# Strip attentions: the norm's steps spread over slots, and opening products placed before the score products

## The edit

The statistics of the next batch's norm, which were four instructions in one slot with the aggregation behind them, and the four normed rows, which were in one slot too, are given one slot each: four slots of statistics, one for the variance, one free, four for the rows. The constants of the slots are set to fit, and the feed-forward part moves with them. On TensorE the products that open a lane's transposed scores (with the waits for their bank and for the maxima's strip) are issued ahead of the slot's score products, and the closing products behind them. The buffer of the softmax's reciprocals gets a second half.

```diff
--- before.py
+++ after.py
@@ -197,12 +197,13 @@
         self.xT_filled = c.counter("xT_filled", KD)
         self.xT_ready = c.counter("xT_ready", KD)
 
-    def moments(self, dve, turn, batch=None, twice=False):
+    def stats(self, dve, turn, batch, t):
+        nc = self.c.nc
+        nc.vector.bn_stats(self.c.stats[:, t, :], self.c.x_cols(batch, t * D, D)).then_inc(self.stats_done.sem, 1)
+
+    def variance(self, dve, turn, twice=False):
 
         c, nc = self.c, self.c.nc
-        batch = turn if batch is None else batch
-        for t in range(NT):
-            nc.vector.bn_stats(c.stats[:, t, :], c.x_cols(batch, t * D, D)).then_inc(self.stats_done.sem, 1)
         dve.wait_ge(self.stats_done.sem, self.stats_done.at(turn, NT))
         nc.vector.memset(c.wait_mark[:, :], 0.0)
         for t in range(NT):
@@ -211,13 +212,21 @@
         grow, floor = (1.0 + LN_EPS, LN_EPS * LN_EPS) if twice else (1.0, LN_EPS)
         nc.vector.tensor_scalar(c.var_eps[:, :], c.mean_var[:, :, 1], grow, floor, ALU.mult, ALU.add).then_inc(self.var_ready.sem, 1)
 
-    def rows(self, dve, turn, batch=None):
+    def moments(self, dve, turn):
+        for t in range(NT):
+            self.stats(dve, turn, turn, t)
+        self.variance(dve, turn)
+
+    def row(self, dve, turn, batch, t):
         c, nc = self.c, self.c.nc
-        batch = turn if batch is None else batch
-        dve.wait_ge(self.rstd_ready.sem, self.rstd_ready.at(turn, 1))
+        if t == 0:
+            dve.wait_ge(self.rstd_ready.sem, self.rstd_ready.at(turn, 1))
+        nc.vector.tensor_scalar(c.xn[:, t, :], c.x_cols(batch, t * D, D), c.mean_var[:, t, 0:1], c.rstd[:, t:t + 1],
+                                ALU.subtract, ALU.mult).then_inc(self.xn_ready.sem, 1)
+
+    def rows(self, dve, turn):
         for t in range(NT):
-            nc.vector.tensor_scalar(c.xn[:, t, :], c.x_cols(batch, t * D, D), c.mean_var[:, t, 0:1], c.rstd[:, t:t + 1],
-                                    ALU.subtract, ALU.mult).then_inc(self.xn_ready.sem, 1)
+            self.row(dve, turn, turn, t)
 
     def pool(self, pool, turn):
         c = self.c
@@ -1429,9 +1438,9 @@
         return b * per_batch * LANES
 
     fed = kind != "rope"
-    MOMENTS, NORMED, FIRST_T, PROJECT = {"rope": (-44, -42, -38, -34), "differential": (-60, -57, -52, -48),
-                                         "splat": (-90, -87, -82, -78)}[kind]
-    FED_MOMENTS, FED_NORMED, FED_T, FED_Y = (MOMENTS - at for at in ((19, 16, 11, 7) if kind == "splat" else (18, 15, 10, 6)))
+    MOMENTS, NORMED, FIRST_T, PROJECT = {"rope": (-50, -40, -38, -34), "differential": (-66, -56, -52, -48),
+                                         "splat": (-96, -86, -82, -78)}[kind]
+    FED_MOMENTS, FED_NORMED, FED_T, FED_Y = (MOMENTS - at for at in ((19, 9, 9, 5) if kind == "splat" else (18, 8, 8, 4)))
     START = FED_MOMENTS if fed else MOMENTS
     ARGUED, BENT = -62, -40
     SUMMED_LAG = 4
@@ -1541,7 +1550,7 @@
         added = sb("added", [P, len(S_BANKS), T])
         pT = sb("pT", [P, 2, HG, LIVE])
         ovT = sb("ovT", [P, 2, T])
-        row_inv = sb("row_inv", [P, NT, HG])
+        row_inv = sb("row_inv", [P, 2, NT, HG])
         if fed:
             ffn_w = sb("ffn_w", [P, KD, D])
             ffn_bias = sb("ffn_bias", [1, 2 * D])
@@ -1796,7 +1805,7 @@
                                             keys[rows, 0:(i + 1) * P], start=True, stop=True)
                 last.then_inc(s_filled.sem, 1)
 
-            def shifted_scores(lane):
+            def open_shifted(lane):
 
                 u, lane_kind, j = unit_of(lane)
                 b, g, m = group_of(u)
@@ -1805,19 +1814,23 @@
                 if lane >= len(E_BANKS):
                     after(pe, exp_done, lane - len(E_BANKS) + 1)
                 rows = slice(STRIP * j, STRIP * (j + 1))
-                s = b * NG + g
                 bank = c.bank[:, E_BANKS[lane % len(E_BANKS)], :]
-                for i, at in () if selected else KEY_LANES[lane_kind]:
-                    for part in range(NT):
+                for i, at in KEY_LANES[lane_kind]:
+                    for part in range(0 if selected else NT):
                         first = at + part * STRIP
                         nc.tensor.matmul(bank[:, first:first + STRIP], future[rows, part, :], eye[rows, :],
                                          start=(at == 0 and part == 0), stop=False, skip_group_check=True)
-                queries = top_strip[:, s % 2, :]
-                if kind == "splat":
-                    for i, at in KEY_LANES[lane_kind]:
-                        nc.tensor.matmul(bank[:, at:at + T - i * P], minus[rows, m, :], queries[rows, i * P:T],
+                    if kind == "splat":
+                        nc.tensor.matmul(bank[:, at:at + T - i * P], minus[rows, m, :], top_strip[rows, (b * NG + g) % 2, i * P:T],
                                          start=(at == 0), stop=False, skip_group_check=True)
-                    queries = queries_of(m, s)
+
+            def shifted_scores(lane):
+                u, lane_kind, j = unit_of(lane)
+                b, g, m = group_of(u)
+                rows = slice(STRIP * j, STRIP * (j + 1))
+                s = b * NG + g
+                bank = c.bank[:, E_BANKS[lane % len(E_BANKS)], :]
+                queries = queries_of(m, s) if kind == "splat" else top_strip[:, s % 2, :]
                 keys = strip["k2" if m and kind == "differential" else "k"][:, s % 3, :]
                 for i, at in KEY_LANES[lane_kind]:
                     last = nc.tensor.matmul(bank[:, at:at + T - i * P], keys[rows, i * P:(i + 1) * P],
@@ -1852,6 +1865,8 @@
                     if make_masks:
                         after(pe, eye_ready, 1)
                         after(pe, future_loaded, future_loaded.per)
+                if 0 <= slot - E_LAG < lanes:
+                    open_shifted(slot - E_LAG)
                 if 0 <= slot < lanes:
                     scores(slot)
                 if 0 <= slot - E_LAG < lanes:
@@ -2156,11 +2171,11 @@
 
                 g, m = divmod(part, maps)
                 rows = bank.rearrange("p (t h d) -> p t h d", t=NT, d=STRIP)
-                link(nc.vector.reciprocal(row_inv[:, :, :], rows[:, :, :, DH1]))
+                link(nc.vector.reciprocal(row_inv[:, part % 2, :, :], rows[:, :, :, DH1]))
                 if two and (m or kind == "splat"):
                     factor = small[:, 3 + (not m):4 + (not m)] if kind == "splat" else small[:, 5:6]
-                    link(nc.vector.tensor_scalar(row_inv[:, :, :], row_inv[:, :, :], factor, None, ALU.mult))
-                scale = row_inv[:, :, :].rearrange("p t (h a) -> p t h a", a=1).broadcast_to([P, NT, HG, DH1])
+                    link(nc.vector.tensor_scalar(row_inv[:, part % 2, :, :], row_inv[:, part % 2, :, :], factor, None, ALU.mult))
+                scale = row_inv[:, part % 2, :, :].rearrange("p t (h a) -> p t h a", a=1).broadcast_to([P, NT, HG, DH1])
                 target = second[:, :, :, :] if m else group_rows(b, g)
                 if m and (b or g):
                     after(dve, combined, b * NG + g)
@@ -2181,27 +2196,25 @@
                 if 0 <= slot < lanes:
                     maxima(slot)
                 for b in range(B):
-                    if fed and slot == batch_slot(b) + FED_MOMENTS:
-                        norm.moments(dve, turn_of(b, True), b, twice=True)
-                    if fed and slot == batch_slot(b) + FED_NORMED:
-                        if b:
+                    for feeding, first, reads in (((True, FED_MOMENTS, None),) if fed else ()) + ((False, MOMENTS, "fy"),):
+                        turn, at = turn_of(b, feeding), slot - batch_slot(b) - first
+                        if at == 0 and reads and fed:
+                            wait_drained(dve, reads, b, 1)
+                        if 0 <= at < NT:
+                            norm.stats(dve, turn, b, at)
+                        if at == NT:
+                            norm.variance(dve, turn, feeding)
+                        if at == NT + 2 and fed and not feeding:
+                            after(dve, m_filled, number["fT", b, KD - 1] + 1)
+                        elif at == NT + 2 and b:
                             after(dve, m_filled, number["xT", b - 1, KD - 1] + 1)
-                        norm.rows(dve, turn_of(b, True), b)
-                    if slot == batch_slot(b) + MOMENTS:
-                        if fed:
-                            wait_drained(dve, "fy", b, 1)
-                        norm.moments(dve, turn_of(b, False), b)
-                    if slot == batch_slot(b) + NORMED:
-                        if fed:
-                            after(dve, m_filled, number["fT", b, KD - 1] + 1)
-                        elif b:
-                            after(dve, m_filled, number["xT", b - 1, KD - 1] + 1)
-                        norm.rows(dve, turn_of(b, False), b)
-                if fed and first_of(FED_MOMENTS):
```

(11 more changed lines are left out.)

## The program it belongs to

```python
def reference(...):
    x = x + _L0_attn_a_ref(_layernorm(x), ...)      # "big": 16 heads of 128
    x = x + _L0_ffn_ref(_layernorm(x), ...)         # fed into the next stage
    x = x + _L0_attn_b_ref(_layernorm(x), ...)      # "differential" strips, two softmax maps
    x = x + _L0_ffn_ref(_layernorm(x), ...)
    x = x + _L1_attn_a_ref(_layernorm(x), ...)      # "splat" strips, plain map and one with splat features
    x = x + _L1_ffn_ref(_layernorm(x), ...)         # "moe"
    x = x + _L1_attn_b_ref(_layernorm(x), ...)      # "rope" strips, one map
    x = x + _L1_ffn_ref(_layernorm(x), ...)
    return x
# one softmax map of a strip stage, per head:
    scores = einsum('bhtd,bhsd->bhts', q, k)        # causal mask, softmax
    attn = einsum('bhts,bhsd->bhtd', probs, v)
```

## Where the time went without the edit

| | |
|---|---|
| median of 3 runs | 3639.68 us (3628.57 to 3642.79) |
| profiled execution, its own time | 3637.93 us |
| its span | 3636.3 us |
| mean granted TensorE clock | 0.955 of full speed |
| TensorE matmul busy | 3445.1 us (95%) |
| VectorE busy | 1742.8 us (48%) |
| ScalarE busy | 1105.8 us (30%) |
| GpSimd busy | 418.2 us (11%) |

### Its profile

The page is one execution under the profiler, slowest core; times in us unless marked ns, Lnnn a source line. Parts: engine busy times, 40 slices in busy tenths (PEclk is TensorE's granted clock), DMA queues, the critical chain, the costliest instruction groups (busy, mean ns, idle before and its releaser), DMA issues. The chain is left out here.

```text
span 3636.3 us, 51293 instructions
## 1 busy us (share of the span) xinstructions
PE 3445.1 (95%) x19198; PEld 2023.2 (56%) x19198; DVE 1742.8 (48%) x6264; ACT 1105.8 (30%) x2251; POOL 418.2 (11%) x569
## 2 busy tenths in 40 slices
PE   8999999997999998799999979999989998899998
PEld 5666666664555554555565554444446665444444
DVE  4455554554566563455655453333346554333333
ACT  2333333331355453244545521000004453100000
POOL 0000000001133243022231210000000000000000
PEclk9999999997799998799999989999999998999999
DMA  2111111110000000000000011222100001122111
GB/s 68 51 39 52 46 42 49 46 46 20 1 1 1 1 1 18 7 1 1 2 1 1 1 56 18 46 33 47 18 16 1 1 2 57 13 33 47 32 32 32
DMA packets 32835, 89.13 MB, mean 25 GB/s; under 512 B 6004, under 2 KB 9716, under 8 KB 30328
## 3 DMA queue, kind: packets, MB, share of 16 engines
q1 hardware_dynamic: 29160, 76.38, 9.2%
q0 software_dynamic: 3472, 9.97, 0.9%
HBM read 67.33 MB, written 2.10 MB: 19 GB/s over the span
## 5 line engine op out<-in xcount | busy, mean ns | idle before, releaser
L2149 DVE CUSTOM_DVE_ANT_0 splat_added<-bank,strip_mask 128x384 f32<-128x384 f32 (+3 forms) x512 | 227.4, 488 | 189.2 <-PE bank L1795 188.5
L2149 DVE CUSTOM_DVE_ANT_0 differential_added<-bank,strip_mask 128x384 f32<-128x384 f32 (+3 forms) x512 | 229.6, 488 | 154.2 <-PE bank L1795 150.6
L1795 PE MATMUL bank<-differential_k_strip,differential_q_strip 32*128 32x512 f32 (+3 forms) x1024 | 265.3, 495 | 5.6 <-DVE differential_q_rows L2149 4.6
L592 DVE COPY big_pT<-bank 128x128 f32<-128x128 f32 (+3 forms) x256 | 125.4, 490 | 300.1 <-PE bank L423 300.1
L1823 PE MATMUL bank<-differential_top_strip,differential_k_strip 32*128 32x512 f32 (+3 forms) x1024 | 262.6, 476 | 1.4 <-ACT differential_pT L1907 1.4
L2699 ACT ACTIVATE moe_silu<-bank 128x512 f32<-128x512 f32 x64 | 38.3, 598 | 738.9 <-PE bank L2594 738.9
L529 ACT ACTIVATE big_probs<-big_masked,big_neg_max 128x128 f32<-128x128 f32 (+3 forms) x256 | 142.7, 558 | 355.3 <-DVE big_neg_max L579 355.3
L1907 ACT ACTIVATE splat_pT<-bank 128x512 f32<-128x512 f32 (+1 forms) x384 | 188.3, 525 | 199.7 <-PE bank L1823 198.4
L1907 ACT ACTIVATE differential_pT<-bank 128x512 f32<-128x512 f32 (+1 forms) x384 | 186.7, 525 | 202.3 <-PE bank L1823 201.8
L402 PE MATMUL bank<-x_normed_T,big_w 128*128 128x512 f32 x512 | 244.1, 600 | 0.8 <-ACT x_normed_T L241 0.7
L2587 PE MATMUL bank<-moe_xeT,moe_w 128*128 128x512 f32 x512 | 236.8, 605 | 0.0
(11 more groups left out here) (389 smaller groups left out, 6760.3 us busy)
## 6 DMA issues: line engine op xcount, KB each, us to landing
big_w<-in_big_w SPq DMA_DIRECT2D x64, 449.0 KB, 3.2
moe_w<-in_moe_w SPq DMA_DIRECT2D x16, 1248.0 KB, 5.6
moe_rep<-moe_softT SPq DMA_DIRECT2D x128, 128.0 KB
big_wo<-in_big_wo POOLq DMA_DIRECT2D x64, 128.0 KB, 2.3
moe_sw<-in_moe_shared SPq DMA_DIRECT2D x2, 1088.0 KB, 5.3
out<-x_resid SPq DMA_DIRECT2D x1, 2048.0 KB, 7.5
x_resid<-in_x POOLq DMA_DIRECT2D x1, 1536.0 KB, 7.7
x_resid<-in_x SPq DMA_DIRECT2D x1, 512.0 KB, 3.9
```

The source lines that it names most:

```text
L592: nc.vector.tensor_copy(pT[:, slot, 0:i + 1, i * P:(i + 1) * P], c.bank[:, TB, 0:(i + 1) * P].rearrange("p (j q) -> p j q", q=P))\
L1795: last = nc.tensor.matmul(bank[:, at:at + (i + 1) * P], queries[rows, i * P:(i + 1) * P], keys[rows, 0:(i + 1) * P], start=True, stop=True)
L2149: last = nc.vector.tensor_tensor_reduce(scratch, bank[:, at:at + width], mask[:, T - width:T], 1.0, -3e38, ALU.add, ALU.max, top)
```

## Timing with the edit

About level: a run takes 0.50% more time than it did.

| | before | after |
|---|---|---|
| median (11 runs each) | 3630.46 us | 3651.58 us |
| lowest to highest | 3625.45 to 3642.79 us | 3635.61 to 3663.00 us |
| profiled execution: span, mean granted clock | 3636.3 us, 0.955 | 3646.4 us, 0.954 |

The ratio is 1.0050, with a 95% interval of 1.0036 to 1.0064: the change makes the kernel slower by 0.5%, some 18 us (the medians alone lie 21 us apart, 0.58%, within the interval).

What follows compares the result with a forecast made beforehand. TensorE was taken to set the pace in all three strip stages, so only its own losses could be won: 5 + 7 + 3 = 15 us off 3640 gives 3625 us, range 3585 to 3650.

Steps and rivals of the forecast that it cites:

- The credit of 5 us for breaking up VectorE's bursts: Strip stages: spreading VectorE's bursts shortens the score products' waits for maxima; 5 us credited of 14.6 us of waits.
- the one-slot distance: Feed-forward transposes follow the last normed row by one slot; named as part of the risk of a slower kernel.
- The credit of 7 + 3 us for the openings: Opening products issued ahead of the scores save 7 us in the splat stage and perhaps 3 us in rope.
- The way to the other side: Every lane: earlier exponential wait, closer fed transposes; 0.03 us on 960 lanes gives about 3660 us; slower, chance 0.15.

## Review

### Why the prediction was wrong

**The outcome and its main cause.** Forecast was 3625 us and faster; measured was 3651.58 us, 0.5% slower. Each half of the change alone makes the kernel slower. The larger effect is that of a wait, not of a product: the change puts TensorE's wait for the older lane's exponentials ahead of the score products in all strip stages, and in the differential stage, which has no opening products, that buys nothing. The sum of the prediction put nothing on it. Moving only these waits in the kernel before gave a ratio of 1.0066 (1.0046 to 1.0085); moving the openings and their waits gave 1.0061; the same with the differential stage spared gave 0.9997 (0.9983 to 1.0011). So in the kernel before that stage's wait alone is worth 0.0064, some 23 us. In the changed kernel it shows more weakly: with the openings and their waits put back the ratio fell from 1.0050 to 1.0028, by 0.0022 with an uncertainty as large. Only with this wait put back in the differential stage and the feed-forward norm four slots earlier as well is there a clear return, 0.0032.

**How it costs.** Hardly by the idle time itself: TensorE is busy 479 of 485 us in the differential stage with the wait behind or ahead. The granted clock there is 0.97 against 0.95, and 485 us x 0.02 is some 10 of the 13 us by which the stage grew. Over whole runs it is the same: span times mean granted clock is 3474 us before, 3476 with only the waits ahead and 3473 with the openings ahead, equal within 3 us, while the mean spans are 26 and 19 us longer than before. The time is lost because TensorE works more of it at 1.2 instead of 2.4 GHz. The Trainium skill, in "TensorE: Matmul & The Clock Gate", section "A second HAM failure mode: psum-queue depth-cycling", describes a kernel in which short idle times of TensorE between groups of matmuls make the clock swing between these two levels; the trace with the openings ahead alone agrees, with a fall to 0.50 behind a pause of 0.86 us. It is not the pause alone: in the kernel before a pause of 0.83 us in the same place left the clock at 1.00. What tips it was not isolated. Nor was the place of the wait told apart from its form: in the differential stage it also became an instruction of its own, 324 more in TensorE's stream.

**The credit of 5 us for breaking up VectorE's bursts.** The step was half right: the score products' waits for the maxima fell by more than that, from 14.6 to 6.1 us (to 7.1 us with the spread norm alone). But TensorE's whole idle time did not fall with them, 191.2 us before and 191.0 after, and the new slots put the feed-forward transposes one slot behind the last normed row instead of five. TensorE stopped there for 1.25 us at 1634 us, and its clock then stood at 0.50 for 27 us. With the openings put back, the spread norm alone gave 1.0028 (1.0009 to 1.0046), some 10 us slower. With that norm four slots earlier the changed kernel went from 1.0050 to 1.0027 (0.9999 to 1.0054), a gain that is not clear of noise, and the stop was gone from its trace. The prediction had named the one-slot distance, but put nothing in its sum for it or for what the clock does behind it. How much that is cannot be told from the pause: a second stop of 1.24 us in the same trace left the clock at 1.00, and one of 1.34 us with the openings put back was followed by some 7 us at 0.50.

**The credit of 7 + 3 us for the openings.** This step failed. It took the openings' place for a cost: since 25 us hold 213 matmuls where there are no openings and 210 others where there are, it put 1.4% of the splat stage, 7 us, on them, and 3 us more on the rope stage, for which no row stands. Openings ahead in the splat and rope stages alone gave 0.9997 with an interval of 0.14%, some 5 us, to either side: no gain that could be measured, and not 10 us. The splat stage still holds 239 matmuls in 25 us after the change. The timeline after shows why there was little to win: a second opening that stands ahead of the scores in the program starts behind them (1779.99 against 1779.83 us), while the scores, which lie on other rows of the array, have gone ahead. In this trace a product held by its own rows does not hold the products on others.

**The way to the other side.** It was named, and came close in time (3660 us), as 0.03 us on each of 960 lanes. That is partly luck: 960 x 0.03 = 29 us on top of 3625 us would be 3654 us, and no row stands behind the 0.03. The mechanism named is the right one, its place and size are not: in the kernel before it is worth some 23 us on the differential's 384 lanes and nothing that could be measured on the 576 others, and it is paid in clock.

**What stays open.** The causes do not add. The early waits alone cost 0.0066, the spread norm alone 0.0028, both together 0.0050; and with both taken out of the change (the differential's waits behind the scores again, the feed-forward norm four slots earlier) 1.0018 (1.0002 to 1.0033) is left. Nor is all of it clock: span times mean granted clock is 3480 us in the change and 3479 with the spread norm alone, some 5 us more than before, and that part was not located. The second half of the buffer of reciprocals, which is in the change too, was not tested by itself. In single profiles the spread norm shortens the differential stage (508.5 us with the openings put back, against 522.4 before) and lengthens the splat stage (578.4 against 567.7), which would let the two offset each other; but the kernel with both taken out took 519.3 us in the differential stage, so this account is not proven. The falls of the clock change their places between executions, and one profile of each kernel is too little to follow them.

### What to carry to other kernels

A wait that is moved along with a product is a change of its own: ask for each stage what the earlier wait buys there, and leave it where it was in the stages that get nothing for it. In a kernel whose bound engine is TensorE at 95% busy, do not price a new pause of a microsecond by its length alone: behind it the clock can stand at half for longer (here 1.25 us of pause and 27 us, 1.34 us and 7 us, 1.24 us and none). Several slots between a producer on another engine and the transposes that read it took the pause away here. When runs of one kernel spread, compare span times granted clock: it helps to tell lost clock from added work or waits.

### What the runs showed of the hardware

Matmuls of float32 and bfloat16 on different strips of 32 rows do not start in the order of the program: the second of two openings that precede the scores in the program started 0.16 us behind them. The Trainium skill ("TensorE: Matmul & The Clock Gate", section "Step-by-step: what each phase is for") says that matmuls keep program order and only weight loads are pulled ahead; by the starts that this trace records that does not hold here.

The mean granted clock of the changed kernel went from 0.950 to 0.958 between executions, and with it the time from 3663.00 to 3635.61 us, while the product of span and clock stayed between 3478 and 3484 us: nearly all the spread of the runs is clock.
